# New loop orders on four engines in the token and recurrence stage of a vision-tower kernel

## What was changed

On ScalarE, GpSimd, VectorE and TensorE the stages of the step are put in another order, and some move by one group against the loop's counter. VectorE's loop starts after 12 steps written out instead of 6 and ends two steps later. The stages themselves, SyncE's loop and the other stages of the kernel are untouched.

```diff
--- before.py
+++ after.py
@@ -520,8 +520,8 @@
                 split_x(At(0, 1))
 
                 def step(k):
-                    for m, stage in ((k.back(5), norm_x), (k.back(1), norm_u), (k.back(4), dev_x), (k.back(2), inputs),
-                                     (k, dev_h), (k.back(-2), split_x), (k.back(2), split_s), (k.back(1), split_u)):
+                    for m, stage in ((k.back(2), inputs), (k.back(-2), split_x), (k, dev_h), (k.back(1), split_u),
+                                     (k.back(2), split_s), (k.back(4), norm_x), (k, norm_u), (k.back(3), dev_x)):
                         if m.valid(NG):
                             stage(m)
                     if k.slot(FOLD) == 4 and k.valid(FOLD * LATE[0]):
@@ -578,10 +578,10 @@
                 def step(k):
                     if k.back(5).valid(NG):
                         add_out(k.back(5))
+                    if k.back(1).valid(NG):
+                        add_bias(k.back(1))
                     if k.back(-2).valid(NG):
                         split_x(k.back(-2))
-                    if k.valid(NG):
-                        add_bias(k)
 
                 run(pool, step, 0, NG + 5, 6, 42, FOLD)
 
@@ -713,15 +713,20 @@
 
                 def step(k):
 
-                    for m, stage in ((k, sum_bias), (k.back(5), scale_x), (k.back(5), shift_x), (k.back(3), of(scan, 0)),
-                                     (k.back(3), of(scan, 1)), (k.back(4), residual), (k.back(1), scale_h),
-                                     (k.back(1), shift_h), (k.back(2), split_u), (k, of(hidden, 0)), (k, of(stats_h, 0)),
-                                     (k.back(3), split_s), (k.back(4), stats_x), (k.back(4), mean_x),
-                                     (k, of(hidden, 1)), (k, of(stats_h, 1)), (k, of(mean_h, 0)), (k, of(mean_h, 1))):
+                    for m, stage in ((k.back(1), of(stats_h, 0)), (k.back(1), of(mean_h, 0)), (k.back(5), mean_x),
+                                     (k.back(1), of(hidden, 1)), (k.back(1), of(stats_h, 1)), (k.back(5), scale_x),
+                                     (k.back(1), of(mean_h, 1)), (k.back(5), shift_x)):
                         if m.valid(NG):
                             stage(m)
-                    fold_bias(k)
-                    low_bias(k)
+                    fold_bias(k.back(1))
+                    for m, stage in ((k.back(3), of(scan, 0)), (k.back(3), of(scan, 1)), (k.back(1), sum_bias)):
+                        if m.valid(NG):
+                            stage(m)
+                    low_bias(k.back(5))
+                    for m, stage in ((k.back(1), scale_h), (k.back(2), split_u), (k.back(1), shift_h), (k, of(hidden, 0)),
+                                     (k.back(4), residual), (k.back(3), split_s), (k.back(4), stats_x)):
+                        if m.valid(NG):
+                            stage(m)
 
                 def gate_weights():
                     dve.wait_ge(x_hi, NG)
@@ -741,7 +746,7 @@
                     for i, c in enumerate((c_be1, c_bo)):
                         v.tensor_copy(spread[:, i * FT:(i + 1) * FT], c.unsqueeze(2).to_broadcast([P, FT, P])).then_inc(pre_in, 1)
 
-                run(dve, step, 0, NG + 5, 6, 42, FOLD)
+                run(dve, step, 0, NG + 7, 2 * FOLD, 42, FOLD)
                 gate_weights()
                 dve.wait_ge(g_hi, 1)
                 v.tensor_tensor(gate_part(wl, W_QKV + 3 * D, QS), gg[:], gate_part(wh, W_QKV + 3 * D, QS).bitcast(F32),
@@ -832,18 +837,19 @@
                         nc.tensor.matmul(ps_fb[:], ones_r[:], acc[:], start=True, stop=True).then_inc(fb_ps, 1)
 
                 def step(k):
+                    if k.back(4).valid(NG):
+                        outputs(k.back(4))
                     if k.back(2).valid(NG):
                         turn_u(k.back(2))
-                    if k.back(4).valid(NG):
-                        outputs(k.back(4))
                     if k.valid(NG):
                         tokens(k, 0)
+                    fold_sum(k.back(1))
+                    if k.valid(NG):
                         tokens(k, 1)
-                    fold_sum(k)
+                    if k.back(2).valid(NG):
+                        inputs(k.back(2))
                     if k.valid(FOLD * LATE[0]):
                         fold(k)
-                    if k.back(2).valid(NG):
-                        inputs(k.back(2))
 
                 run(pe, step, 0, NG + 4, 6, FOLD * (LATE[0] - 1), FOLD)
                 for c in range(FOLD):
```

## What the kernel has to compute

```python
h = patches @ W.T + b
u = layernorm(h)
Bu = (u @ W_B.T + b_B) * dt
x_t = A_bar * x_(t-1) + Bu_t            # scan over the 196 tokens of an image
h1 = h + xs @ W_C.T + b_C + u @ W_D.T + b_D
x2 = layernorm(h1)                       # goes to attention and the experts
```

## The kernel as it stood

| what | value |
|---|---|
| median of 3 runs | 1209.47 us (1208.86 to 1212.51) |
| the profiled execution: its own time / its span | 1209.03 us / 1207.2 us |
| mean granted TensorE clock, share of full speed | 0.982 |
| busy: TensorE matmul / weight load | 1078.9 us (89%) / 1022.3 us (85%) |
| busy: VectorE / ScalarE / GpSimd | 1005.5 us (83%) / 723.6 us (60%) / 767.9 us (64%) |

### One profiled run, no edit

One profiled execution on the slowest core, in us unless ns is written; L12 is line 12 of the kernel. 1 busy time (PEld: TensorE's weight loads), 2 busy tenths in 40 slices (PEclk: granted clock), 3 DMA queues, 4 the chain that ended last, 5 costly groups with the idle time before them and its releaser, 6 DMA issues. The chain is left out here.

```text
span 1207.2 us, 35894 instructions
## 1 busy us (share of the span) xinstructions
PE 1078.9 (89%) x11008; PEld 1022.3 (85%) x11009; DVE 1005.5 (83%) x2829; ACT 723.6 (60%) x1616; POOL 767.9 (64%) x1055
## 2 busy tenths in 40 slices
PE   0899999999998999986999999999999977777773
PEld 0799999999998989976999999999999966666662
DVE  5388888888889898982788888888888877999997
ACT  3265656565665657553778787888877833444442
POOL 1366766666676777630466767677676771787777
PEclk9899999999999999998999999999999998999997
DMA  6444545454454556334153343333333347777772
GB/s 204 152 151 132 181 141 177 141 181 143 139 170 129 177 162 182 97 104 142 57 183 124 127 135 121 123 128 125 131 122 122 114 142 210 222 226 223 222 223 72
DMA packets 97646, 182.79 MB, mean 151 GB/s; under 512 B 12351, under 2 KB 62785, under 8 KB 96258
## 3 DMA queue, kind: packets, MB, share of 16 engines
q1 hardware_dynamic: 82820, 141.02, 39.2%
q0 software_dynamic: 13312, 39.75, 8.9%
q10 hardware_dynamic: 1440, 1.07, 0.3%
HBM read 115.04 MB, written 67.80 MB: 151 GB/s over the span
## 5 line engine op out<-in xcount | busy, mean ns | idle before, releaser
L559 POOL TENSOR_TENSOR xl<-xf,xh 128x512 fp32r<-128x512 f32 x141 | 189.3, 1370 | 172.9 <-ACT xh L472 172.9
L318 PE MATMUL ps_h<-wh,xh 128*128 128x256 f32 x588 | 166.7, 283 | 4.9 <-DVE xl L707 4.9
L318 PE MATMUL ps_h<-wh,xl 128*128 128x256 f32 x588 | 166.9, 284 | 0.0
L318 PE MATMUL ps_h<-wl,xh 128*128 128x256 f32 x588 | 166.6, 283 | 0.0
L1536 POOL DMA_INDIRECT out<-res,c_idx x106 | 123.0, 1160 | 52.5 <-issue 37.8
L1670 PE MATMUL c_ps_y<-w,yt 128*128 x424 | 112.4, 393 | 41.7 <-ACT c_py L1500 37.8
L1128 POOL DMA_INDIRECT bins<-rows,slot_i x98 | 109.8, 1120 | 60.0 <-POOL slot_i L1122 40.6
L1670 PEld LDWEIGHTS c_ps_y<-w,yt 128*128 128x128 f32 x424 | 73.2, 192 | 59.6 <-issue 52.3
L318 PE MATMUL b<-x2h,wh 128*128 128x256 f32 x392 | 119.1, 304 | 4.2 <-DVE x2l L1156 3.6
L318 PEld LDWEIGHTS ps_h<-wh,xh 128*128 128x128 f32 x588 | 113.1, 192 | 5.7 <-DVE xl L707 5.6
L318 PEld LDWEIGHTS ps_h<-wl,xh 128*128 128x128 f32 x588 | 112.1, 191 | 0.1
(11 more groups left out here) (286 smaller groups left out, 4012.4 us busy)
## 6 DMA issues: line engine op xcount, KB each, us to landing
xf<-xt SPq DMA_DIRECT2D x49, 768.0 KB, 5.1
row<-bins SPq DMA_DIRECT2D x106, 257.5 KB, 3.2
h_dram<-h1b SPq DMA_DIRECT2D x49, 256.0 KB, 5.3
x_dram<-x2o SPq DMA_DIRECT2D x49, 256.0 KB, 5.4
x<-x_dram SPq DMA_DIRECT2D x98, 128.0 KB, 2.8
rows<-h_dram SPq DMA_DIRECT2D x98, 128.0 KB
w1s<-w1t SPq DMA_DIRECT2D x6, 1024.0 KB, 7.0
w2s<-w SPq DMA_DIRECT2D x8, 516.0 KB, 6.3
```

The source lines that it names most:

```text
L318: last = nc.tensor.matmul(out_ps, a, b, start=(first and i == 0), stop=(i == len(terms) - 1))
L559: last = nc.gpsimd.tensor_tensor(xl[:, p, part], xf[:, p, part], xh[:, p, part].bitcast(F32), ALU.subtract)
```

## Forecast, written ahead of the run

TensorE was taken to set the pace in the changed stage; removing 5 us of its 6.2 us idle late in it gave 1209.5 - 5 = 1204.5 us, range 1197 to 1214 us.

## On the chip

Run time went down by 0.79%.

The changed kernel took 1201.1 us (median of 5 runs, 1198.4 to 1203.0) against 1210.3 us: a ratio of 0.9921, 95% interval 0.9901 to 0.9941. The profiled execution took 1199.49 us, with a span of 1197.7 us. It is 9.2 us faster; 5 us were forecast.

What follows compares the result with a forecast made beforehand.

Steps and rivals of the forecast that it cites:

- TensorE has nothing to win while it is full: Stretch 120:180 us: TensorE busy all the time, 481 matmuls in 60 us, so nothing is won there.
- the gain lies in the later stretches: TensorE starves in 360:420 (3.5 us idle) and 420:480 (2.7 us), nearly all named as waits for ul.
- The gain was sized by TensorE's idle time: From 360 to 480 us: waits for ul mostly go, saving 5 us of TensorE's 6.2 us idle.
- TensorE's order (outputs ahead of the transposes): Outputs before turn_u leaves only 36 token matmuls, 4.5 us, between turn_u and inputs, where 60 (7.5 us) and the fold stood.
- ScalarE's earlier cast: ScalarE takes split_u ahead of norm_x and norm_u; uh, taken as 0.7 us, must fit with ul in 4.5 us.
- the waits for ul: TensorE's waits on ps_b for VectorE's ul: 9.7 us in nine waits, part of it in the drain; expected mostly to go.
- Two readings of the loops: Claimed ScalarE's split_u moves ahead of norm_x and norm_u, and VectorE's residual and sl move from ahead of ul to behind.
- The danger named: Scans and sl under GpSimd's xl cost 1 us more per step, VectorE paces at 10.2 us: about 1218 us; slower, chance 0.18.
- The drain: End of the changed stage: expected to stay within a microsecond or two, since a chain of latencies sets it.

## Looking back

### Why the prediction was right in direction and short in size

The main cause of the measured 9.2 us: in the last 19 or so steps of the token and recurrence stage VectorE, not TensorE, set the pace of the old kernel, because its instructions with two SBUF inputs waited for GpSimd's; VectorE's new order lets fewer of them come second. With GpSimd's work cut to a small part and all old orders kept, the kernel took 1195.9 us instead of 1210.2 us; with VectorE's new order alone it took 1201.1 us, as with the whole change. The low part sl, for one, lasted 1.46 us on average from 360 to 480 us in the old kernel and 0.68 us with GpSimd's work cut.

- **TensorE has nothing to win while it is full, and the gain lies in the later stretches: right.** While TensorE also works on the products of the experts' weights (the folds), the step took 10.22 us before and 10.23 us after. In the 19 steps that follow, the transposes of u, of which TensorE does one set per step, show 184.85 us before and 173.17 us after.
- **The gain was sized by TensorE's idle time, 5 us of 6.2 us from 360 to 480 us: the mis-sized step.** The idle time did go, to 0.2 us, but the 19 steps became 11.7 us shorter. Three things are known to be left out. A matmul is shown as 0.28 us long while the next can start 0.12 us after it, so the first 0.16 us of each wait count as busy. The granted clock, 0.97 from 420 to 480 us before and 1.00 after, is worth at most 0.03 x 60 = 1.8 us, an estimate. And the forecast left out the idle time outside those two stretches, 0.9 us from 480 to 520 us. The count of matmuls was the better measure: from 300 to 480 us 490 + 462 + 464 = 1416 before and 497 + 502 + 506 = 1505 after, 89 more, which at 0.12 us is 10.7 us.
- **TensorE's order (outputs ahead of the transposes) and ScalarE's earlier cast were to take the waits for ul away: wrong.** With TensorE's old order put back the changed kernel took 1199.0 us; with the new orders of TensorE, ScalarE and GpSimd but VectorE's old one it took 1215.4 us, 5 us slower than the kernel before. With VectorE's order alone TensorE has no wait for ul left from 360 to 480 us, where it had 5.7 us. Two readings of the loops were off as well. Followed over the end of the loop, ScalarE cast uh ahead of the normalised values in the old order too (uh at 437.7, then x2o at 438.2 and u at 439.2 us); what moved is uh ahead of the cast sh. And sl stood behind ul in VectorE's old order already; of the two only the residual sum moved behind it. So the direction came out right by VectorE's part of the change, and in part by luck: the parts of TensorE and ScalarE that the forecast leaned on gave nothing by themselves.
- **The danger named, that VectorE's time depends on what GpSimd does beside it and could pace the kernel: a real mechanism, with its sign turned.** It already bound the old kernel in its late steps, and the change eased it. sl went from 1.46 to 1.09 us and the scans from 1.11 to 0.74 us, while acc (the bias sums) rose from 0.49 to 0.99 us. The Trainium skill's page "SBUF — State Buffer" ("Who interferes with whom") gives the rule that an instruction with at most one SBUF input, outside the two-port modes, does not contend with GpSimd; ul, with one input in PSUM, agrees: it kept 0.67 to 0.69 us in the old kernel, in the changed one and with GpSimd's work cut.
- **The drain was to stay within a microsecond or two: right.** At the transposes of u in one of the last full steps the changed kernel leads by 10.8 us (507.06 to 496.22 us), and at VectorE's first instruction of the next stage by 12.5 us (549.43 to 536.96 us). At the last of the attention stage's k-by-q matmuls it is 12.5 us still (965.8 to 953.3 us), and the spans of the two profiled executions keep 9.5 us of it. So 3 us go behind the attention stage, in the routing and the experts; no run was made on that, and it stays open.

Two more things were tried and neither is the cause. The most visible move in VectorE's loop, the bias sums (acc) from ahead of the scans to behind them, made the old kernel no faster when done alone (1212.0 us, where the old kernel took 1209.0 us in the same rounds) and cost nothing when undone in the new one (1200.0 us): it hands the loss from the scans to acc. What remains is the rest of VectorE's new order, with sl directly behind the residual sum; which single move among those shortens sl was not tried. How much comes from shorter instructions and how much from fewer gaps between dependent ones can only be estimated: VectorE's busy share from 360 to 480 us times the mean late step (9.75 us before, 9.12 us after, 9.11 us with VectorE's order alone) is (55.02 + 54.33) / 120 x 9.75 = 8.9 us a step before, (56.04 + 54.22) / 120 x 9.12 = 8.4 us after, and 8.2 us with VectorE's order alone. The instructions are the same, so shorter lengths make up some 0.5 us of the 0.63 us by which the late step fell.

### What to carry to other kernels

When the mean length of an instruction differs between stretches or from another of equal size, look at what the neighbouring engine does in those microseconds: the lengths may be waits, and a new order changes them though it adds and removes nothing. A full engine hides the next limit, so read each phase by itself; here VectorE's bound appeared only when TensorE's folds stopped. Size a starved TensorE by counts of matmuls per stretch or by the distance between steps, not by its idle time alone.

### What the runs showed that was not expected

- The loss to GpSimd can be handed on: with the bias sums (acc) moved behind the scans in the old kernel, the scans became 0.38 us shorter each and acc 0.66 us longer, and the time hardly moved (1209.0 to 1212.0 us in the same rounds). VectorE got rid of it by coming first: with its new order alone, an sl that began 0.05 us ahead of a part of xl took 0.68 us, and that part 1.77 us instead of 1.29 us.
- The new orders of TensorE, ScalarE and GpSimd together made the kernel slower without VectorE's (1215.4 us, ratio 1.0044) and cost nothing with it (1201.1 us, as with VectorE's alone).
